# First cross attention's opening: fourth folded product earlier, value bias later among the first maxima, masked rows by one VectorE operation

### What does this kernel compute?

```python
q = jnp.einsum('bsc,hcd->bhsd', xn, wq)      # 16 heads, D = 32, 56 rows a batch item
k = jnp.einsum('btc,hcd->bhtd', yn, wk)      # 1500 keys, 64 channels
v = jnp.einsum('btc,hcd->bhtd', yn, wv)
a = jax.nn.softmax(jnp.einsum('bhsd,bhtd->bhst', q, k) * D ** (-0.5), axis=-1)
...
o = jnp.einsum('bhst,bhtd->bhsd', a, v)
x_out = x + o @ li1_w + li1_b
```

### What was edited?

The fourth folded product moves on TensorE from between the first maxima to ahead of the transposes of the norm `ln_x2`, in the PSUM bank of the first one; ScalarE copies it ahead of the queries' casts. The value bias's products move from behind the first maxima into the place that the folded product had, in bank 7, and its copy to ahead of the third chunk's queries. The four ScalarE operations that write unit 0's masked rows become one VectorE operation over 4 x 128 columns. Two of the later units' maxima, not three, run ahead of the first score; the third comes in the next slot. They wait for the query chunks that they read, not for all.

```diff
@@ pe_max
         if n >= len(self.MAX_BANKS):
             pe.wait_ge(self.mx_read, n - len(self.MAX_BANKS) + 1)
+        for r in self.layer.max_bank_ready(self.MAX_BANKS[n]) if n < len(self.MAX_BANKS) else []:
+            pe.wait_ge(*r)
...
+    def dve_first_rows(self, dve):
+
+        nc, K = self.K.nc, self.K
+        dve.wait_ge(self.mt_done, 1)
+        n, rows = len(self.layer.BLOCKS[0]), self.layer.BLOCK
+        nc.vector.tensor_tensor(self.layer.rows_tile()[0:n, 0:n * rows].rearrange("p (b r) -> p b r", b=n),
+                                over(K.ps[0:n, self.ROW_BANK, 0:rows], n), along(K.minus_block[0:n, 0:n], rows),
+                                ALU.mult).then_inc(self.row_done, n)
...
@@ act
-                if st == 0 and i == 0:
-                    self.layer.act_value_bias(act)
...
-    MAX_FIRST, MAX_AT = 3, (FEW, MANY, FEW, FEW)
-    Q_BANKS, VB_BANK, O_BANKS, M_BANKS = (6, 7), 5, (0, 1), (5, 3, 2, 7)
+    MAX_FIRST, MAX_AT = 2, (FEW, MANY, FEW, FEW)
+    Q_BANKS, O_BANKS, M_BANKS = (6, 7), (0, 1), (5, 3, 2, 5)
+    VB_BANK = 7
...
@@ pe_fold
             pe.wait_ge(self.w_loaded[c // 2], 16)
+            if self.M_BANKS[c] in self.M_BANKS[:c]:
+                pe.wait_ge(self.m_copied, self.M_BANKS.index(self.M_BANKS[c]) + 1)
...
@@ max_ready
-        if w == 0:
-            chunk = (self.BLOCKS[0][b] + self.BLOCK - 1) // (4 * SQ)
+        if w < UNITS // NB:
+            chunk = (self.BLOCKS[w][b] + self.BLOCK - 1) // (4 * SQ)
             return [(self.ql_done, NB * chunk + 1)]
         return [(self.ql_done, NB * HEADS // 4)] + [self.high_ready] * self.unit(w)[0]
+
+    def max_bank_ready(self, bank):
+
+        return [(self.ql_done, NB * HEADS // 4)] if bank in self.Q_BANKS else []
...
@@ TensorE
             xl0.pe_fold(pe, range(3))
             bg.pe(pe, NKC - 1)
+            xl0.pe_fold(pe, range(3, 4))
             ln_x2.pe(pe)
...
             xa0.pe_first_max(pe, 0)
+            pe.wait_ge(xl0.m_copied, 4)
             xa0.pe_first_max(pe, 1)
 
             pe.wait_ge(xl0.ql_done, 2 * NB)
-            xl0.pe_fold(pe, range(3, 4))
+            xl0.pe_aside(pe)
             xl0.pe_queries(pe, 2)
-            pe.wait_ge(xl0.ql_done, 2 * NB)
             xa0.pe_first_max(pe, 2)
+            pe.wait_ge(xl0.vb_copied, 1)
             xl0.pe_queries(pe, 3)
             xa0.pe_first_max(pe, 3)
 
             pe.wait_ge(xa0.first_max, 3)
             bg.pe(pe, 2)
             xa0.pe_max_rows(pe, 0)
-            xl0.pe_aside(pe)
 
             pe.wait_ge(bg.high_done, n_first + 2)
             xa0.pe_ahead(pe)
             xa0.pe(pe)
             xa0_out.pe_base(pe)
-            pe.wait_ge(xl0.vb_copied, 1)
             xa0_out.pe(pe, range(2))
...
@@ ScalarE
             bg.act(act, 1)
+            xl0.act_fold(act, range(3, 4))
             xl0.act_queries(act, 0)
             xl0.act_queries(act, 1)
             load_table(ACT.Exp)
-            xl0.act_fold(act, range(3, 4))
+            xl0.act_value_bias(act)
             xl0.act_queries(act, 2)
             xl0.act_queries(act, 3)
             bg.act(act, 2)
-            xa0.act_max_rows(act, 0)
             xa0.act(act)
...
@@ VectorE
             xl0.dve_queries(dve, 2, range(1, NB))
+            xa0.dve_first_rows(dve)
             xl0.dve_queries(dve, 3)
```

More of the change, by code:

```diff
@@ L993, in pe_fold, with value_bias_psum @@
             pe.wait_ge(self.w_loaded[c // 2], 16)
+            if self.M_BANKS[c] in self.M_BANKS[:c]:
+                pe.wait_ge(self.m_copied, self.M_BANKS.index(self.M_BANKS[c]) + 1)
             nc.tensor.matmul(ps[:, self.M_BANKS[c], :], self.WQT[:, c, :], self.WKM[:, c, :], start=True, stop=True
                              ).then_inc(self.m_done, 1)
+    def value_bias_psum(self):
+        return self.K.ps[:, self.VB_BANK, 0:4]
     def pe_aside(self, pe):
-        nc, ps = self.K.nc, self.K.ps
+        nc = self.K.nc
         pe.wait_ge(*self.wv_loaded)
         for c in range(4):
-            last = nc.tensor.matmul(ps[:, self.VB_BANK, c:c + 1], self.wv[0:CTX_C, 128 * c:128 * c + 128], self.lny_b[0:CTX_C, :],
+            last = nc.tensor.matmul(self.value_bias_psum()[:, c:c + 1], self.wv[0:CTX_C, 128 * c:128 * c + 128], self.lny_b[0:CTX_C, :],
                                     start=True, stop=True, skip_group_check=True)
@@ L1012, in act_value_bias @@
         act.wait_ge(self.vb_done, 1)
-        self.K.nc.scalar.copy(self.vbias[:, :], self.K.ps[:, self.VB_BANK, 0:4]).then_inc(self.vb_copied, 1)
+        self.K.nc.scalar.copy(self.vbias[:, :], self.value_bias_psum()).then_inc(self.vb_copied, 1)
     def act_aside(self, act):
@@ L1285, in dve_early @@
         pass
-    def act_value_bias(self, act):
-        pass
     def act_aside(self, act):
@@ L1305, in max_ready, with max_bank_ready @@
         return [(self.q_pool, 6)] if self.BLOCKS[w][b] >= HEADS * SQ else [(self.q_pool, 2), (self.q_act, 2)]
+    def max_bank_ready(self, bank):
+        return []
     def scores_ready(self, w):
```

### What did one profiled run look like?

The page is one execution under the profiler, slowest core; times in us unless marked ns, Lnnn a source line. Parts: engine busy times, 40 slices in busy tenths (PEclk is TensorE's granted clock), DMA queues, the critical chain, the costliest instruction groups (busy, mean ns, idle before and its releaser), DMA issues.

```text
span 190.2 us, 4139 instructions; the slowest of 8 cores (189.9 to 190.2 us)
## 1 busy us (share of the span) xinstructions
PE 179.4 (94%) x1631; PEld 136.0 (72%) x1631; DVE 108.0 (57%) x241; ACT 112.5 (59%) x276; POOL 57.6 (30%) x63
## 2 busy tenths in 40 slices
PE   8979888999999999999999899999899999899994
PEld 8956556756746746555488899786578788689994
DVE  5379788988576654302063362369979896143321
ACT  3147877558865555764444564646759586844552
POOL 1654768450699970000021300136000001003000
PEclk9999999999999999999999999999999999999999
DMA  5999970000001999969950000499200000000000
GB/s 148 230 254 272 378 258 2 2 0 3 2 0 40 202 203 235 202 139 376 293 170 3 0 2 3 153 345 300 90 0 0 3 3 3 2 3 0 0 3 12
DMA packets 4463, 20.61 MB, mean 108 GB/s; under 512 B 670, under 2 KB 1906, under 8 KB 3420
## 3 DMA queue, kind: packets, MB, share of 16 engines
q1 hardware_dynamic: 4300, 20.08, 38.1%
q10 hardware_dynamic: 144, 0.27, 0.4%
HBM read 15.68 MB, written 0.06 MB: 83 GB/s over the span
## 4 chain that ended last, share of the span: by engine, by line
PE 80%; DVE 10%; ACT 5%; POOL 2%; issue 2%; POOLq 0%
PE ps L1113 10%; PE ps L735 8%; PE ps L1432 8%; PE ps L1423 7%; PE ps L1106 6%; PE ps L117 6%; PE ps L1327 6%; PE ps L1339 6%; PE ps L1107 5%; DVE xa_MX L897 4%; PE ps L535 2%; PE ps L249 2%; ACT arena L872 2%; PE ps L541 1%; POOL ln_rstd L192 1%
## 5 line engine op out<-in xcount | busy, mean ns | idle before, releaser
L872 ACT ACTIVATE arena<-ps 125x448 f32<-125x448 f32 x96 | 47.7, 539 | 22.0 <-PE ps L1107 13.2
L908 DVE TENSOR_REDUCE xa_MP<-ps 112x1 f32<-112x500 f32 (+1 forms) x72 | 45.1, 673 | 15.5 <-PE ps L735 14.5
L1459 ACT ACTIVATE arena<-ps,consts 128x112 f32<-128x112 f32 x64 | 17.2, 359 | 11.9 <-PE ps L1432 11.9
L192 POOL TENSOR_TENSOR ln_rstd<-ln_mv,minus_half 112x1 f32<-112x1 f32 x9 | 5.7, 630 | 59.3 <-DVE ln_mv L173 55.9
L1113 PE MATMUL ps<-arena,ytw 125*64 125x448 f32 x96 | 20.7, 552 | 0.0
L1327 PE MATMUL ps<-Q,KS 128*125 128x224 f32 x96 | 19.1, 287 | 1.3 <-ACT Q L847 1.1
L1327 PEld LDWEIGHTS ps<-Q,KS 128*125 128x125 f32 x96 | 16.0, 186 | 5.1 <-ACT arena L872 2.0
L1106 PE MATMUL ps<-Q,YH 128*125 128x448 f32 x48 | 19.1, 397 | 0.0
L1107 PE MATMUL ps<-QM,YLM 128*125 128x448 f32 x48 | 17.6, 366 | 0.0
L1432 PE MATMUL ps<-xnT,W 128*128 128x112 f32 x128 | 16.8, 277 | 0.0
L735 PE MATMUL ps<-KS,Q 128*112 128x500 f32 x42 | 16.6, 407 | 0.0
(11 more groups left out here) (186 smaller groups left out, 298.1 us busy)
## 6 DMA issues: line engine op xcount, KB each, us to landing
W<-in_w SPq DMA_DIRECT2D x4, 2048.0 KB
KS<-W SPq DMA_DIRECT2D x12, 375.0 KB, 6.9
arena<-in_a SPq DMA_DIRECT2D x2, 512.0 KB, 8.4
arena<-in_a SPq DMA_DIRECT2D x1, 1024.0 KB, 9.9
arena<-in_a SPq DMA_DIRECT2D x3, 256.0 KB, 8.6
V<-in_fold SPq DMA_DIRECT2D x1, 768.0 KB, 12.2
arena<-in_ctxT SPq DMA_DIRECT2D x3, 250.0 KB, 8.5
arena<-in_ctx SPq DMA_DIRECT2D x2, 336.0 KB
```

Of the source, the lines that this page charges most:

```text
L872: nc.scalar.activation(exps, scores, ACT.Exp, scale=self.scale).then_inc(self.exp_done, 1)
L908: nc.vector.tensor_reduce(K.xa_MP[rows, i:i + 1], K.ps[rows, self.MAX_BANKS[n % len(self.MAX_BANKS)], 0:KC], axis=AX.X, op=ALU.max).then_i ...
L1459: nc.scalar.activation(K.hT[:, e % 2, f, :], ps[:, self.H_BANKS[e % 2], T * f:T * f + T], ACT.Gelu, bias=self.b1[:, NF * e + f:NF * e + f ...
```

### How long did it take before?

| | before |
|---|---|
| time, median of 3 runs (lowest to highest) | 192.6 us (192.24 to 192.87) |
| the profiled execution, its own time | 192.1 us |
| its span, slowest core | 190.2 us |
| TensorE (PE) busy | 179.4 us, 94% |
| ScalarE (ACT) busy | 112.5 us, 59% |
| VectorE (DVE) busy | 108.0 us, 57% |
| GpSimd (POOL) busy | 57.6 us, 30% |
| chain that ended last | PE 80%, DVE 10%, ACT 5%, POOL 2%, issue 2% |

### What was expected?

VectorE was taken to bound the opening, and TensorE the kernel from the second key transposes on. A gain of 0.6 less 0.22 and 0.05, about 0.35 us, gave 192.2 us, range 191.6 to 192.7.

### Did it help?

New time over old: 1.0026, so close to no change.

| | before | after |
|---|---|---|
| time, median (lowest to highest), 16 runs each | 192.63 us (192.24 to 192.87) | 193.06 us (192.63 to 193.57) |
| ratio to before | 1 | 1.0026, 95% interval 1.0017 to 1.0035 |
| the profiled execution's span, slowest core | 190.2 us | 191.3 us |
| spans of the eight cores | 189.9 to 190.2 us | 190.5 to 191.3 us |

A forecast was written before the change was run, and what follows sets the result against it.

The forecast's parts named there:

- The put-off maximum costs TensorE its own 0.22 us: From the background transposes at 46.15 us on, TensorE bounds the kernel and pays 0.22 us again for the postponed maximum.
- a way to the other side: Norm's transposes and first query casts delayed some 0.2 us, later units' maxima late 0.1 to 0.2 us a unit: 192.8 us.
- The fourth folded product and the value bias only swap places: Between the first maxima, both hold TensorE about 1 us, and the maxima on VectorE hide either.
- With the bias gone from behind the transposes, about 0.35 us come back: Behind the first maxima, TensorE still waits for ScalarE's key copy until 41.0 us, so only 0.35 of 0.98 us returns.
- First scores 0.75 us earlier: One maximum less ahead (about 0.3 us) and masked rows by VectorE let the first scores start at about 41.5 us.
- 0.6 us left at the second key transposes: At the background transposes that waited at 46.15 us, 0.6 us of the gain was expected to remain.
- a wait of TensorE for VectorE in the third slot: VectorE writes masked rows before the last query parts, so its later maxima begin about 0.3 us later and TensorE waits.
- The folded product fits ahead of the norm's transposes: It fits into the 0.88 us that TensorE idled there, with perhaps 0.05 us too much.
- VectorE writes the masked rows by about 41.2 us: Ahead of the first scores, VectorE writes unit 0's rows at about 41.2 us; before, they kept ScalarE until 41.99.

### Why was the prediction wrong?

The measured loss has one main cause: the maximum that was taken out of the work ahead of the first score and put off by one slot. Row maxima of unit 1 (batch item 0, second eight heads) are taken while unit 0 runs, and TensorE turns them by a transpose at the end of unit 0. With the series a slot later, its last two 500-key maxima fall behind a VectorE operation that waits for ScalarE (the low part of the keys), where before only the last one did; the unit maximum ends at 52.80 instead of 52.49 us, and TensorE, which bounds the kernel there, waits for it before it can turn the row maxima and go on with the values. With two maxima instead of three ahead of the first score and nothing else changed, the kernel before went from 192.47 to 193.18 us (ratio 1.0028, interval 1.0009 to 1.0048); in the changed kernel with only this put right, by one more slot for a maximum in unit 0, the time came back to 192.47 us.

The whole change adds up from three parts, measured on the mean of the eight cores from the first query product to the first product of the output projection. Two maxima ahead instead of three: 0.56 us lost (64.52 to 65.08). Folded product, masked rows by VectorE and the narrower waits together: 0.27 us won (65.08 to 64.81). The value bias moved among the first maxima: 0.13 us lost (64.81 to 64.94). That is 0.42 us, and the medians lie 0.43 us apart.

Point by point, on one core of each kernel, counted from its first query product:

- *The put-off maximum costs TensorE its own 0.22 us, as TensorE bounds the kernel from there.* This is the step that failed. It cost 0.49 us from the second key transposes (46.15 us before) to behind the turn to unit 1, and 0.14 us from there on, 0.63 us in all. The 0.49 us are no product's time, since TensorE executes as many maximum products there as before; they are the wait for a maximum that stands late in VectorE's list: TensorE idles for 0.33 us ahead of the transposes, and these then stand on the chain for 0.27 us instead of 0.11. The product's own time falls in the third unit (unit 2), which grew by 0.10 us with one product more. The turns to the units behind unit 1 cost 0.05 and 0.10 us; at the turn to unit 1 the key transposes share the list, and the loss is there. The prediction named late transposes only as a way to the other side and gave them 0.1 to 0.2 us a unit: the right mechanism, but not in its sum, and at this turn less than half of what it cost.
- *The fourth folded product and the value bias only swap places, and the first maxima hide either.* Wrong by 0.31 us. Before, the cast of the third chunk's queries was done at 36.17 us and VectorE, busy with the second maximum, took it at 36.27 us. With the bias in that place the cast was done at 36.55 us, and the third maximum began 0.31 us later. The slack was under 0.1 us, not enough for the 0.38 us by which the cast came later. With the queries put ahead of the bias, that maximum started at its old time, and the stretch from the first queries to the output projection was 0.25 us shorter.
- *With the bias gone from behind the transposes, about 0.35 us come back.* Nearly right: from the key products to the first later maximum it was 3.03 us before and 2.72 us after, 0.31 us. It paid just for the point above.
- *First scores 0.75 us earlier, 0.6 us left at the second key transposes.* Measured 0.16 and 0.28 us, since 0.31 us had been lost ahead of them, and two maxima take 0.73 us where three took 0.88, so that one fewer is worth 0.15 us and not 0.3. Between the first score and those transposes the prediction took off 0.15 us for a wait of TensorE for VectorE in the third slot; the stretch became 0.12 us shorter instead (3.90 to 3.78 us), with 0.18 us of idle weight loading at that wait where there had been 0.24.
- *The folded product fits ahead of the norm's transposes, 0.05 us too much.* Right that it fits, and the 0.05 us did not show either: VectorE's operation ahead of the transposes ends about 0.05 us before they start in both kernels, with the transposes at 28.87 us and the first queries at 29.72 us.
- *VectorE writes the masked rows by about 41.2 us.* They were ready at 41.49 us (one operation of 0.68 us at 40.81), later by the 0.3 us of the second point, and still ahead of the scores at 42.09; no wait of TensorE ends with them.

So of the predicted sum, 0.6 won up to the second key transposes less 0.22 and 0.05 (0.33 us, given as about 0.35), the first term measured 0.28, the second 0.63 and the third nothing: 0.35 us slower on these two cores.

### What carries over to other kernels?

When an operation is put off, price it by the list that it lands in, not by the engine that bounds the kernel: if a consumer waits for the last of a series, every slot by which the series ends later counts, above all behind an operation that itself waits. Read each place where that series is awaited, since slack at two of three turns says nothing of the third. And two jobs of about equal length don't swap for free when other work queues behind them: look at how much slack the copy that follows has.

### What did the runs show of the hardware?

TensorE did not load weights ahead across the change to the bias's 64-row product. Timeline before, core 5, the folded product behind the second first maximum's products, whose last matmul ends at about 33.8 us:

```profile
32.85 0.53 PEld L698 LDWEIGHTS ps<-YH,Q 128*128 128x128 f32 x3 [0.31 <-DVE Q L1064]
...
33.42 0.41 PEld L994 LDWEIGHTS ps<-V 128*128 128x128 f32 x2
```

and after, core 5, the bias in that place:

```profile
32.92 0.53 PEld L698 LDWEIGHTS ps<-YH,Q 128*128 128x128 f32 x3 [0.37 <-issue]
...
33.80 0.96 PEld L1017 LDWEIGHTS ps<-consts,arena 64*128 64x128 f32 x8 [0.35 <-issue]
...
34.78 0.97 PEld L1056 LDWEIGHTS ps<-xnT,W 128*128 128x128 f32 x8
```

The 128-row load starts at 33.42 us, right behind the loads ahead of it and while the products still stream; the 64-row loads leave TensorE's loading idle for 0.35 us and start at 33.80 us, and the next 128-row load in turn only when they are done. In the changed kernel with the queries put ahead of the bias, their loads started right behind the maximum's (33.61 us) and the 64-row loads at 34.80 us, when the queries' last product was about to end. The Trainium skill, page "TensorEngine Tiling (Array Packing)", section Key Properties, says that changing the tiling mode drains TensorE; the trace agrees, with 0.35 us of idle loading here, if the 64-row product counts as another mode. That the row count is the cause was not isolated by a run of its own.

The opening repeats to within 0.03 us from run to run and from core to core, counted from the first query product: the third first maximum's timeline start was 6.85 or 6.86 us on all eight cores before, 7.16 to 7.18 us after. The whole times of the two kernels spread by 0.6 and 0.9 us, and the first query product itself came between 29.27 and 30.69 us over the profiled cores. Differences of 0.3 us are read in the trace from a common mark, or not at all.
